# Path masks of an alignment stage: two batches per instruction, in float16, with the slab as the outer dimension

## The diff under test

ScalarE no longer takes part in the masks. `EB` is float16. Once, during the hops, GpSimd writes the row number of each partition and slab 57 times side by side (`rows16x`) and clears `U`. For a pair of batches VectorE subtracts the row numbers from the 57 edges of all 15 slabs in one instruction (`above`, 2 x 855 elements), compares the result with zero in a second (`begun`), and makes the masks of each batch with a third and fourth (15 x 56 elements each): upper edge not below the row, times lower edge not above it. `Pm` stays f32 and keeps its two buffers. The subtraction of the next pair is issued between the comparison and the masks of a pair.

```diff
--- before.py
+++ after.py
@@ -196,21 +196,27 @@
         never16 = sb("never16", [P, P], F16)
         minusb = sb("minusb", [P, P], BF16)
         rowc2 = sb("rowc2", [C, NS])
-        rowc21 = sb("rowc21", [C, NS])
...
-        EB = work[0:C, 6 * N_B:6 * N_B + NB * ZW].rearrange("c (b j) -> c b j", b=NB)
+        EB = work[0:C, 6 * N_B:6 * N_B + NB * ZW // 2].bitcast(F16).rearrange("c (b j) -> c b j", b=NB)
         assert NB * ZW + 2 * SLOT <= 2 * N_B and NB * ZW <= 2 * N_B
+        EDGES = NJ + 1
+        above = [work[0:C, (2 + 2 * r) * N_B:(2 + 2 * r) * N_B + EDGES * NS + 1].bitcast(F16).rearrange(
+            "c (b n) -> c b n", b=2) for r in range(2)]
+        assert EDGES * NS + 1 <= 2 * N_B
+        o_rows = 6 * N_B + NB * ZW // 2
+        rows16x = work[0:C, o_rows:o_rows + (EDGES * NS + 1) // 2].bitcast(F16)[:, 0:EDGES * NS].rearrange(
+            "c (s x) -> c s x", s=NS)
+        assert o_rows + (EDGES * NS + 1) // 2 <= 8 * N_B
...
-        A_RING = 6
-        Am = work[0:C, o_am:o_am + A_RING * 2 * NJ].rearrange("c (a n) -> c a n", a=A_RING)
+        begun = work[0:C, o_am:o_am + EDGES * NS].bitcast(F16).rearrange("c (b n) -> c b n", b=2)
...
+            pool.wait_ge(s_hit, 1)
+            nc.gpsimd.memset(U, 0.0).then_inc(s_laid, 1)
+            nc.gpsimd.tensor_copy(rows16x, rowc2[:, :].unsqueeze(2).broadcast_to([C, NS, EDGES])).then_inc(s_laid, 1)
...
-            def path_starts(g):
-
-                for s in range(NS):
-                    i = g * NS + s
-                    if i >= A_RING:
-                        act.wait_ge(s_pm, i - A_RING + 1)
-                    nc.scalar.activation(Am[:, i % A_RING, :].rearrange("c (b j) -> c b j", j=NJ),
-                                         EB[:, 2 * g:2 * g + 2, s:s + NJ], ACT.Relu, scale=-1.0,
-                                         bias=rowc21[:, s:s + 1]).then_inc(s_am, 1)
-
...
-            act.wait_ge(s_ebc, 2)
-            path_starts(0)
             act.wait_ge(s_fold, 1)
             nc.scalar.activation(fold[:, :], ps[3], ACT.Copy).then_inc(s_fold_sb, 1)
-            for g in range(1, NB // 2):
-                path_starts(g)
             for g in range(NB // 2):
                 path_sums(g)
...
-            nc.vector.tensor_scalar(rowc21[:, :], rowc2[:, :], 1.0, None, ALU.add)
...
-            nc.vector.memset(U, 0.0)
+            def edges_less_rows(g):
+
+                ve.wait_ge(s_ebc, g // 2 + 1)
+                nc.vector.tensor_tensor(
+                    above[g % 2][:, :, 0:EDGES * NS].rearrange("c b (s x) -> c b s x", s=NS),
+                    bass.AP(tensor=EB.tensor, offset=EB.offset + 2 * g * ZW,
+                            ap=[EB.ap[0], [ZW, 2], [1, NS], [1, EDGES]]),
+                    rows16x.unsqueeze(1).broadcast_to([C, 2, NS, EDGES]), ALU.subtract
+                    ).then_inc(s_above, 1)
+
+            def edges_not_above(g):
+
+                ve.wait_ge(s_above, g + 1)
+                if g:
+                    ve.wait_ge(s_pm, 2 * g)
+                nc.vector.tensor_scalar(begun, above[g % 2][:, :, 0:EDGES * NS], 0.0, None, ALU.is_le
+                                        ).then_inc(s_begun, 1)
+
+            def path_masks(g):
+
+                ve.wait_ge(s_begun, g + 1)
+                if g >= 2:
+                    ve.wait_ge(s_ex, g - 1)
+                for par in range(2):
+                    nc.vector.scalar_tensor_tensor(
+                        out=Pm[:, g % 2, :, par * NJ:(par + 1) * NJ],
+                        in0=above[g % 2][:, par, 0:EDGES * NS].rearrange("c (s x) -> c s x", s=NS)[:, :, 1:EDGES],
+                        scalar=0.0, in1=begun[:, par, :].rearrange("c (s x) -> c s x", s=NS)[:, :, 0:NJ],
+                        op0=ALU.is_ge, op1=ALU.mult
+                        ).then_inc(s_pm, 1)
+
+            ve.wait_ge(s_laid, 2)
             ve.wait_ge(s_eb, 1)
             for half in range(2):
                 b0, b1 = half * NB // 2, (half + 1) * NB // 2
                 nc.vector.tensor_copy(EB[:, b0:b1, :], ps[half][0:C, 0:NB // 2 * ZW].rearrange(
                     "c (b j) -> c b j", b=NB // 2)).then_inc(s_ebc, 1)
-            ve.wait_ge(s_ebc, 2)
-
-            for i in range(NB // 2 * NS):
-                g, s = i // NS, i % NS
-                if s == 0 and g >= 2:
-                    ve.wait_ge(s_ex, g - 1)
-                ve.wait_ge(s_am, i + 1)
-                nc.vector.scalar_tensor_tensor(
-                    out=Pm[:, g % 2, s, :].rearrange("c (b j) -> c b j", j=NJ),
-                    in0=EB[:, 2 * g:2 * g + 2, s + 1:s + 1 + NJ], scalar=rowc2[:, s:s + 1],
-                    in1=Am[:, i % A_RING, :].rearrange("c (b j) -> c b j", j=NJ), op0=ALU.is_ge, op1=ALU.min
-                    ).then_inc(s_pm, 1)
+            edges_less_rows(0)
+            for g in range(NB // 2):
+                edges_not_above(g)
+                if g + 1 < NB // 2:
+                    edges_less_rows(g + 1)
+                path_masks(g)
             ve.wait_ge(s_gate, 1)
             memory_layer()
             attention_layer()
@@ -1432,7 +1453,7 @@
 
             def sums(g, slabs):
                 if slabs[0] == 0:
-                    pe.wait_ge(s_pm, NS * (g + 1))
+                    pe.wait_ge(s_pm, 2 * (g + 1))
                     pe.wait_ge(s_nat2[2 * g], 16)
                     pe.wait_ge(s_nat2[2 * g + 1], 16)
                 for s in slabs:
```

More of the change, by code:

```diff
@@ L347, in build_gated_layers @@
         s_kpl = [[sem(f"key_parts_loaded{r}_{half}") for half in range(2)] for r in range(3)]
-        s_am = sem("path_starts_ready")
+        s_above = sem("edges_less_rows_ready")
+        s_begun = sem("edges_not_above_ready")
+        s_laid = sem("slab_rows_laid")
         s_pm = sem("path_masks_ready")
```

## The computation

```python
def _align_one(small, large):                 # small: context 1500 x 128, large: layernorm(x) 56 x 128
    D = _pairwise_euclidean(small, large)
    R = _dtw_cost(D)
    i_idx, j_idx, valid = _backtrack(R, T_small, T_large)
    contrib = small[i_idx] * valid[:, None].astype(small.dtype)
    expanded = jnp.zeros((T_large, d), dtype=small.dtype).at[j_idx].add(contrib)
    return expanded
...
x = x + jnp.tanh(g_xattn[0]) * _L0_xattn_ref(ctx_1024, _layernorm(x, axis=-1))
x = x + jnp.tanh(g_ffn[0]) * _L0_ffn_ref(_layernorm(x, axis=-1), ...)
x = x + jnp.tanh(g_xattn[1]) * _L1_xattn_ref(_layernorm(x, axis=-1), ctx_1024, ctx_1024, ...)
x = x + jnp.tanh(g_ffn[1]) * _L1_ffn_ref(_layernorm(x, axis=-1), ...)
```

## Where the time went without the edit

| what | value |
|---|---|
| time, median of three runs | 544.5 us (543.71 to 544.67) |
| profiled execution: its own time | 546.93 us |
| profiled execution: span | 545.2 us |
| PE busy | 418.6 us (77%) |
| DVE (VectorE) busy | 375.3 us (69%) |
| ACT (ScalarE) busy | 263.0 us (48%) |
| POOL (GpSimd) busy | 86.2 us (16%) |
| chain that ended last, by engine | PE 49%; DVE 33%; issue 8%; POOL 6%; ACT 2%; DMA 2% |

### One profiled run, no edit

One profiled execution on the slowest core, in us unless ns is written; L12 is line 12 of the kernel. 1 busy time (PEld: TensorE's weight loads), 2 busy tenths in 40 slices (PEclk: granted clock), 3 DMA queues, 4 the chain that ended last, 5 costly groups with the idle time before them and its releaser, 6 DMA issues.

```text
span 545.2 us, 9803 instructions
## 1 busy us (share of the span) xinstructions
PE 418.6 (77%) x3837; PEld 245.2 (45%) x3837; DVE 375.3 (69%) x993; ACT 263.0 (48%) x449; POOL 86.2 (16%) x101
## 2 busy tenths in 40 slices
PE   3998887786888696200328789999999999679995
PEld 1444433334555483000113356666666666444442
DVE  7456999999666784866686668889888982361112
ACT  4264888765422591100101166666666667534442
POOL 2000000000100005677980000210210221000000
PEclk9998999978999887655558599999999999959999
DMA  8500375333622105953180001673574390000000
GB/s 287 207 2 0 115 207 173 107 104 119 174 81 61 54 2 130 217 139 89 35 170 0 1 1 36 137 161 80 106 170 98 81 306 3 2 0 1 0 0 17
DMA packets 28701, 50.03 MB, mean 92 GB/s; under 512 B 2448, under 2 KB 18384, under 8 KB 28656
## 3 DMA queue, kind: packets, MB, share of 16 engines
q1 hardware_dynamic: 26832, 45.74, 31.2%
q0 software_dynamic: 1536, 3.67, 2.6%
q10 hardware_dynamic: 288, 0.00, 0.0%
HBM read 39.96 MB, written 9.45 MB: 91 GB/s over the span
## 4 chain that ended last, share of the span: by engine, by line
PE 49%; DVE 33%; issue 8%; POOL 6%; ACT 2%; DMA 2%; DVEq 0%; POOLq 0%
PE banks L1557 7%; PE banks L1533 7%; DVE mx L1005 7%; POOL arena L543 6%; PE banks L1585 5%; PE banks L1627 5%; DVE work L1214 4%; DVE arena L1185 4%; PE banks L1635 4%; PE banks L1501 3%; PE banks L1271 2%; PE banks L1409 2%; PE banks L1275 2%; PE banks L1441 2%; DVE work L1180 2%
## 5 line engine op out<-in xcount | busy, mean ns | idle before, releaser
L1005 DVE TENSOR_REDUCE mx<-banks 112x1 f32<-112x500 f32 x192 | 121.0, 674 | 22.2 <-PE banks L1533 22.2
L769 ACT ACTIVATE arena<-banks 128x896 f32<-128x896 f32 x96 | 87.9, 917 | 45.8 <-PE banks L1585 45.2
L1533 PE MATMUL banks<-ctxT,arena 128*112 128x500 bf16 x144 | 57.6, 411 | 5.0 <-DVE mx L1005 2.6
L1557 PE MATMUL banks<-arena 128*32 128x112 f32 (+1 forms) x1536 | 57.1, 265 | 0.9 <-ACT arena L769 0.8
L1557 PEld LDWEIGHTS banks<-arena 128*32 128x32 f32 (+1 forms) x1536 | 33.7, 109 | 20.9 <-issue 18.3
L1214 DVE SCALAR_TENSOR_TENSOR work<-twice,banks,arena 128x202 f32<-128x202 f32 x68 | 29.5, 434 | 18.9 <-PE banks L1409 18.9
L1585 PEld LDWEIGHTS banks<-arena,ctxT 128*128 128x128 bf16 (+1 forms) x576 | 37.3, 104 | 9.7 <-issue 1.9
L1585 PE MATMUL banks<-arena,ctxT 128*128 128x112 bf16 (+1 forms) x576 | 40.9, 213 | 0.0
L543 POOL DMA_INDIRECT arena<-in_w_tab,idx x32 | 34.0, 1064 | 12.6 <-issue 9.5
L1185 DVE TENSOR_TENSOR_SCAN arena<-work,arena 128x100 f32<-128x100 f32 x70 | 29.9, 426 | 7.5 <-ACT work L622 5.1
L1362 PE MATMUL banks<-wts,ctxT 128*128 128x128 f32 x192 | 34.1, 279 | 0.3 <-ACT arena L679 0.3
(11 more groups left out here) (255 smaller groups left out, 752.6 us busy)
## 6 DMA issues: line engine op xcount, KB each, us to landing
ctxT<-key_parts SPq DMA_DIRECT2D x36, 375.0 KB, 6.2
key_parts<-arena SPq DMA_DIRECT2D x32, 281.2 KB, 2.9
ctxT<-in_ctx_T SPq DMA_DIRECT2D x12, 500.0 KB, 8.7
arena<-key_parts SPq DMA_DIRECT2D x12, 375.0 KB, 7.6
ctxT<-in_ctx_nat SPq DMA_DIRECT2D x5, 750.0 KB
arena<-in_ctx_nat SPq DMA_DIRECT2D x3, 750.0 KB
arena<-in_L_ffn_W SPq DMA_DIRECT2D x1, 2048.0 KB, 8.4
arena<-in_fold_w SPq DMA_DIRECT2D x1, 768.0 KB, 5.9
```

The lines of the kernel that those rows point to most:

```text
L769: nc.scalar.activation(Pt[0:rows, g % 2, :].rearrange("p (a n) -> p a n", a=2), banks[0:rows, 2 + 2 * (g % 2):4 + 2 * (g % 2), 0:HQ // 2], ...
L1005: nc.vector.tensor_reduce(mx3[:, b % 2, u // NPIECE, u % NPIECE:u % NPIECE + 1], ps[k % (6 if b == 0 else 2)][0:2 * NJ, 0:PIECE], AX_X, AL ...
L1533: nc.tensor.matmul(ps[k % ring][0:2 * NJ, 0:PIECE], QP[:, u // NPIECE, b, :], KP[b % 3][:, u // NPIECE, (u % NPIECE) * PIECE:(u % NPIECE + ...
L1557: last = nc.tensor.matmul(ps[6 + b % 2][q:q + 32, o:o + 2 * NJ], vals[0:rows, v0:v0 + 32], Pt[0:rows, g % 2, 2 * t * NJ:2 * (t + 1) * NJ], ...
```

## Timing with the edit

About level: a run takes 0.41% less time than it did.

The changed kernel takes 544.39 us (median of 20 runs, 542.31 to 547.94) against 546.82 us for the kernel before (20 runs beside them, 543.71 to 549.12). The ratio is 0.9959, 95% interval 0.9939 to 0.9979: faster by 2.2 us or 0.4%, and somewhere from 1.1 to 3.3 us. The median of 544.5 us given for before was one of three runs; in more runs the same kernel spreads over 5 us, so only times taken side by side are compared here.

What follows compares the result with a forecast made beforehand. The prediction took TensorE's row of four sums to bound the path. From 544.5 us, closing two gaps (0.9 us) and perhaps 0.4 us of handover, taken as 1.1 us, gave 543.4 us, range 542.6 to 545.4.

Steps and rivals of the forecast that it cites:

- The costs per instruction: VectorE's mask work per pair: subtraction about 1.04 us, comparison 0.6 us, masks about 1.09 us each; 3.8 to 4.3 us per pair.
- The feared case: Subtraction over overlapping windows with odd rows of 57 takes about 1.9 us; first sum starts 1.7 us later, kernel 545.9 us.
- The start of the sums: TensorE's first sum, behind the first pair's masks: two subtractions make 4.86 us after the copies, start unchanged at 190.4 us.
- The two gaps: TensorE's waits for masks before the third and fourth pair, 0.59 us and 0.30 us: both close, 0.9 us.
- 0.4 us of handover: Between the two gaps in TensorE's sums: perhaps 0.4 us more saved, beside the 0.9 us.
- the length of the first sum: TensorE's sum for the first pair of batches, taken as 5.53 us.
- The size: Whole kernel: 543.4 us, range 542.6 to 545.4; faster by over 0.2% 0.45, within 0.2% 0.37, slower 0.18.

## Review

### Why the prediction was right, and what it left out

**The main cause.** The masks no longer hold up the sums. Before the change TensorE stopped for the masks of the third and the fourth pair, 0.59 us and 0.30 us (0.59 us and 0.28 us in a second trace); after it, in both traces, it did not stop at all. Two things changed for the masks. In the kernel as it stands, the third pair's masks can be written only when the first sum gives their buffer back; VectorE then needed 3.8 us before the change and 1.98 us after it, because the subtraction and the comparison are done ahead (read from the traces; no run took this away alone). Beneath that, the pace of a pair fell from 4.2 us, which was ScalarE's (0.28 us per mark without a pause, where VectorE took 0.25 us with marks in stock), to VectorE's 3.57 us. That the stage follows the pace is shown by runs: with the clock held up by filling products, the stretch from the end of the hops to the first layer norm took 24.82 us in the old form and 22.03 us in the new one, and slowing only VectorE's comparison in the new form brought it to 25.34 us. In the kernel as it stands more than half of that 2.79 us is hidden, because the first sum runs mostly at 1.2 GHz and masks are made behind it: 25.01 and 25.04 us before, 24.56 and 23.79 us after. At like clocks the change is worth 1.2 us in the stage.

**The costs per instruction were right.** The prediction added up VectorE's work for a pair from rows. The float16 subtraction of 1,710 elements was put at 1.04 us and took 1.06 us; the comparison, put at 0.6 us without a row, took 0.61 us; the two mask instructions, put at 2.18 us, took 1.96 us together. A pair cost 3.57 us, below the 3.8 to 4.3 us forecast. The feared case, in which windows with odd rows of 57 run at one element per cycle (1.9 us), did not come. The Trainium skill, Vector Engine (DVE) Microarchitecture Reference, section 5.1, says that pairs of 16-bit elements are taken of the whole stream when there are two sources, so that one may span two rows of odd length, and that 4-byte alignment makes no difference; the 1.06 us agree.

**The start of the sums hardly moved, as forecast.** The prediction started from the end of the copies at 185.58 us, which is this line of the timeline of before, and reached 190.4 us:

```profile
184.77 0.81 DVE L1229 COPY work<-banks 100x284 f32<-100x284 f32 x2 [0.76 <-PE banks L1422]
```

The sums started 7.72 us after the hops before and 7.55 to 7.56 us after, since the first pair pays for two subtractions. That order has a price: with the second subtraction behind the first masks the sums started 0.84 us sooner.

**The two gaps closed, and were worth more than their idle time.** The forecast was 0.9 us for the two waits and perhaps 0.4 us of handover, 0.9 to 1.3 us, of which it took 1.1 us. From the end of the first sum to the start of the fourth, the kernel before took 7.65 us (195.90 to 203.55 us) and the changed kernel in its second trace 6.26 us (193.42 to 199.68 us, the latter 4.12 us ahead of the layer norm as in the kernel before): 1.39 us. A product's record lasts 0.27 us, but the next one starts 0.055 us behind it when none waits, so each stop should cost some 0.2 us more than its idle time shows, an estimate that gives 0.59 + 0.30 + 2 x 0.22 = 1.33 us. So the 0.4 us of handover was about right.

**Taken as fixed, and not so: the length of the first sum.** The prediction used the 5.53 us of one trace, and did not reckon with a clock that moves. It is 5.5 us where the clock is back 11.9 us after the hops, 5.9 us at 12.3 us and 6.6 us at 13.9 us, these two in traces of one program. In the first pair of traces this took back 1.1 us, so that the stage differed by 0.45 us only: 0.16 us at the start and 1.39 us behind the first sum were won, 1.1 us lost in it. The Trainium skill, TensorE: Matmul & The Clock Gate, section on the HAM clock gate, says that the number of products at the lower clock varies from run to run of the same kernel; the two traces of the changed kernel agree.

**The size.** The measured 544.39 us lie in the range of 542.6 to 545.4 us, but that is in part luck: the kernel before took 546.82 us beside it, and not the 544.5 us the forecast started from, and 1.1 us less than 546.82 us would have been 545.7 us, outside the range. The start was 2.3 us too low and the saving too small, and the two errors partly cancel. Forecast were 1.1 us less; measured were 2.2 us (1.1 to 3.3) and, in a second set, 2.0 us (1.0 to 3.0). The stage accounts for 0.45 to 1.25 us in the traces. The 2.65 us by which the spans differ before the stage are not the change's: the hops ended at 180.0 to 180.6 us in four traces and at 182.7 to 183.2 us in four, with kernels of old and new form in both sets. The part behind the stage took 336.7 to 339.3 us in the new form and 337.5 to 340.0 us in the old. So 1 us or so of the measured gain is placed nowhere; a gain of 1.2 us alone would lie within both intervals, and neither a win elsewhere nor chance is shown.

### What to carry to other kernels

When two engines hand slabs to a third, write down when each supply is due and when it is asked for, in turn: a faster supply is worth only the stops that it ends, and a consumer at half clock hid more than half of them here. Where two engines work in lockstep, find the one that never pauses: it sets the pace. Where a buffer comes free late, move ahead of it all work that does not write it. Count a stop of pipelined products from start to start; here its idle time understated it by some 0.2 us. And compare two traces stretch by stretch before giving a difference of spans to a change; here 2.65 us of 3.9 us came before the stage that was changed.

### What was not expected of the hardware

- A one-source float16 comparison of 1,710 elements from SBUF to SBUF took 0.61 us, and the next instruction started 0.52 us behind it: 0.30 ns per element, where the two-source subtraction started its follower after 0.98 us, 0.57 ns per element.
- The granted clock fell 1.3 us after TensorE's last product in the first trace of before (at 187.7 us, with the wait from 186.46 us), and 3.2 us after it in the first trace of after (at 187.05 us, with the wait from 183.81 us). In the second trace of after it fell 1.7 us after the last product, at 185.47 us, and was back at 192.30 us, where in the first it was back at 193.88 us: the later fall went with the later return, and left more of the first sum at 1.2 GHz.
- Holding the clock up with 17 filling products shortened the stage of the changed kernel by 1.8 to 2.5 us and its time by nothing that could be measured (544.83 us beside 544.91 us).
- The early part, up to the first scan, falls in two groups. VectorE's first scan started at 33.90 to 34.26 us in four traces and at 31.27 to 31.78 us in four, with kernels of old and new form in both groups, and the same four had the later end of the hops.
